# An attention and feed-forward kernel on one core: tail buffers laid over what the last pair of heads has done with, and the first weight loads, conversions and one output split moved into its last ten steps

## The edit

Four things are changed, and the amount of work stays the same.

- **Layout.** Buffers in on-chip memory are put in another order, early and late ones, so that `o_hi`, `o_lo`, `w_int`, the scales and `w_flt` lie over what the last pair has done with by its step 38 to 46 (the tokens, the query weights, the unrotated queries, the tables). `x_res` and `sdown` lie over what it uses to its end.
- **SP.** In the last pair the transfers 0 to 7 of the gate and up weights are issued one by one behind the transposing transfers of steps 38 to 45. Transfers 8 to 11 and the scales follow after step 47, then `x_res` and `sdown` behind the waits for the last exponential and maximum. The waits for the last six transposing transfers, `gmap_ok` and `w_split` are gone.
- **DVE.** `to_float(0)`, `(1)` and `(2)` stand behind the low halves of steps 43, 44 and 45, `o_lo` of q = 0 behind that of step 46, and `to_float(3)` behind the loop, ahead of `o_lo` of q = 1. `to_float(4)` moves from q = 7 to q = 5, and `to_float(5)` from behind q = 7 to q = 6, right behind `invert`.
- **ACT and PE.** ACT makes `o_hi` of q = 0 in step 44, behind the exponential of step 45. PE starts `attend(0)` once the exponential of step 45 is made, and waits for the last one at q = 1, between `add_values` and `turn_gate_up(0)`.

```
@@ -229,25 +229,25 @@
+        o_hi = sl("o_hi", [P, 4, 512], F32R)
+        o_lo = sl("o_lo", [P, 4, 512], F32R)
         w_int = sl("w_int", [P, 4, HID], I32)
-        sdown = sl("sdown", [P, D], F32)
-        x_res = sl("x_res", [P, 4, D], F32)
-        w_flt = sl("w_flt", [P, 4, HID], F32)
...
+        w_flt = sl("w_flt", [P, 4, HID], F32)
...
+        sdown = sl("sdown", [P, D], F32)
+        x_res = sl("x_res", [P, 4, D], F32)
...
+            def load_gate_up(t):
+                w, n = (wq_gate, wq_up)[t // HT], t // 2
+                rows = min(P, HID - t % HT * P)
+                sp.dma_start(w_int[0:rows, n % 4, t % 2 * D:(t % 2 + 1) * D],
+                             w[t % HT * P:t % HT * P + rows, :]).then_inc(s[f"wint_in{n % 4}"], 16)
...
+                    elif p == PAIRS - 1 and STEPS - 10 <= k < STEPS - 2:
+                        if k == STEPS - 10:
+                            sp.wait_ge(s["projected"], PAIRS * UNITS)
+                            sp.wait_ge(s["q_lo_ok"], PAIRS * UNITS)
+                            sp.wait_ge(s["roped"], PAIRS * UNITS)
+                        load_gate_up(k - (STEPS - 10))
+
+            sp.wait_ge(s["gmapped"], PAIRS + 1)
+            sp.wait_ge(s["wflt_ok"], 1)
+            load_gate_up(8)
+            load_gate_up(9)
+            load_scales()
+            sp.wait_ge(s["wflt_ok"], 2)
+            load_gate_up(10)
+            load_gate_up(11)
             sp.wait_ge(s["exped"], PAIRS * STEPS)
             sp.wait_ge(s["maxed"], PAIRS * STEPS)
-            sp.wait_ge(s["q_lo_ok"], PAIRS * UNITS)
-            sp.wait_ge(s["roped"], PAIRS * UNITS)
-            sp.wait_ge(s["gmap_ok"], PAIRS)
-            sp.wait_ge(s["w_split"], PAIRS)
...
+            sp.dma_start(x_res[:, :, :], x_v[0]).then_inc(s["xres_in"], 16)
+            sp.dma_start(sdown[:, :], s_down.partition_broadcast(P)).then_inc(s["scales_in"], 16)
...
-            pe.wait_ge(s["exped"], PAIRS * STEPS)
-            pe.wait_ge(s["maxed"], PAIRS * STEPS)
-
+            pe.wait_ge(s["exped"], PAIRS * STEPS - 2)
...
+                if q == 1:
+                    pe.wait_ge(s["exped"], PAIRS * STEPS)
...
+                    if p == PAIRS - 1 and k == STEPS - 4:
+                        act.wait_ge(s["projected"], PAIRS * UNITS)
+                        high_out(0, out_T[:, 0, 0:512], 1)
...
+                    if p == PAIRS - 1 and STEPS - 5 <= k < STEPS - 2:
+                        to_float(k - (STEPS - 5))
+                    if p == PAIRS - 1 and k == STEPS - 2:
+                        low_out(0)
+            dve.wait_ge(s["gmapped"], PAIRS + 1)
+            to_float(3)
...
             for q in range(PAIRS):
-                dve.wait_ge(s["o_hi_ok"], q + 1)
-                dve.tensor_tensor(o_lo[:, q % 4], out_T[:, q, 0:512], o_hi[:, q % 4].bitcast(F32), ALU.subtract)\
-                    .then_inc(s["o_lo_ok"], 1)
-                if q >= 3:
-                    to_float(q - 3)
+                if q:
+                    low_out(q)
                 if q >= 4:
                     low_up_gate(q - 4)
+                if q == 5:
+                    to_float(4)
                 if q == 6:
                     invert(LAST, 1)
-            to_float(5)
+                    to_float(5)
```

More of the change, by code:

```diff
@@ L343, in turn, with load_scales @@
                 sp.dma_start_transpose(probT[:, a:a + w, :], split_of(g, 2)).then_inc(s[f"turned{g % TURN_SEMS}"], 16)
+            def load_gate_up(t):
[3 more added lines that the diff above has]
+                             w[t % HT * P:t % HT * P + rows, :]).then_inc(s[f"wint_in{n % 4}"], 16)
+            def load_scales():
+                for scale, tile in ((s_gate, sgate), (s_up, sup)):
+                    with nc.allow_non_contiguous_dma(reason="704 scales, once"):
+                        sp.dma_start(tile[:, 0:HT - 1], scale[0:(HT - 1) * P].rearrange("(t p) -> p t", p=P))\
+                            .then_inc(s["scales_in"], 16)
+                    sp.dma_start(tile[0:HTAIL, HT - 1:HT], scale[(HT - 1) * P:HID].rearrange("(p a) -> p a", a=1))\
+                        .then_inc(s["scales_in"], 16)
             for p in range(PAIRS):
@@ L354, in _ @@
                         load_value_weights(p, k - 4)
-            for g in range(PAIRS * STEPS - TURN_SEMS, PAIRS * STEPS):
-                sp.wait_ge(s[f"turned{g % TURN_SEMS}"], turned_in(g))
+                    elif p == PAIRS - 1 and STEPS - 10 <= k < STEPS - 2:
[4 more added lines that the diff above has]
+                        load_gate_up(k - (STEPS - 10))
@@ L387, in _ @@
+            sp.dma_start(x_res[:, :, :], x_v[0]).then_inc(s["xres_in"], 16)
+            sp.dma_start(sdown[:, :], s_down.partition_broadcast(P)).then_inc(s["scales_in"], 16)
+            n = 12
             for a in range(KT):
@@ L1080, in take_side, with high_out @@
                     take_turned(pair, p * UNITS + j, j % UNITS)
+            def high_out(q, tokens, used):
+                act.wait_ge(s["o_used"], used)
+                copy(o_hi[:, q % 4], tokens).then_inc(s["o_hi_ok"], 1)
             LATER = ("project", "turn_out", "turn_wo", "value_map")
@@ L1096, in _ @@
                             take_side(p, k, what, j)
-            def high_out(q, tokens, used):
-                act.wait_ge(s["o_used"], used)
-                copy(o_hi[:, q % 4], tokens).then_inc(s["o_hi_ok"], 1)
+                    if p == PAIRS - 1 and k == STEPS - 4:
+                        act.wait_ge(s["projected"], PAIRS * UNITS)
+                        high_out(0, out_T[:, 0, 0:512], 1)
             def take_attended(c):
@@ L1328, in _, with to_float, low_out @@
             low_keys(3)
+            def to_float(n):
+                dve.wait_ge(s[f"wint_in{n % 4}"], 32 if n < 4 else 64 if n < 6 else 48)
+                if n >= 4:
+                    dve.wait_ge(s["fw_psum"], n - 3)
+                parts = [(P, 0, HID)] if n >= 6 else [(P, 0, D), (HTAIL, D, 2 * D)] if n % 3 == 2 else [(P, 0, 2 * D)]
+                for rows, c0, c1 in parts:
+                    m = dve.tensor_scalar(w_flt[0:rows, n % 4, c0:c1], w_int[0:rows, n % 4, c0:c1],
+                                          -ZERO_POINT, None, ALU.add)
+                m.then_inc(s["wflt_ok"], 1)
+            def low_out(q):
+                dve.wait_ge(s["o_hi_ok"], q + 1)
+                dve.tensor_tensor(o_lo[:, q % 4], out_T[:, q, 0:512], o_hi[:, q % 4].bitcast(F32), ALU.subtract)\
+                    .then_inc(s["o_lo_ok"], 1)
             for p in range(PAIRS):
@@ L1351, in _ @@
                             take_absorbed(p + 2)
-            def to_float(n):
-                dve.wait_ge(s[f"wint_in{n % 4}"], 32 if n < 4 else 64 if n < 6 else 48)
-                if n >= 4:
-                    dve.wait_ge(s["fw_psum"], n - 3)
-                parts = [(P, 0, HID)] if n >= 6 else [(P, 0, D), (HTAIL, D, 2 * D)] if n % 3 == 2 else [(P, 0, 2 * D)]
-                for rows, c0, c1 in parts:
-                    m = dve.tensor_scalar(w_flt[0:rows, n % 4, c0:c1], w_int[0:rows, n % 4, c0:c1],
-                                          -ZERO_POINT, None, ALU.add)
-                m.then_inc(s["wflt_ok"], 1)
+                    if p == PAIRS - 1 and STEPS - 5 <= k < STEPS - 2:
[4 more added lines that the diff above has]
+            to_float(3)
             def low_up_gate(n):
```

48 lines of the change are left out of this document (13 added, 35 removed).

## The computation

```
q = (x @ wq.T).reshape(B, S, N_HEADS, QK_HEAD)
...
scores = (jnp.einsum('bshc,btc->bsht', q_lat, kv_cache) + jnp.einsum('bshr,btr->bsht', q_pe, k_pe)) * SCALE
...
attn = jax.nn.softmax(scores, axis=-1)
out_lat = jnp.einsum('bsht,btc->bshc', attn, kv_cache)
out = jnp.einsum('bshc,hdc->bshd', out_lat, wkv_b_h[:, NOPE:])
return out.reshape(B, S, N_HEADS * VDIM) @ wo.T
...
    W = (wq.astype(jnp.float32) - ZERO_POINT) * scale[:, None]
    return jnp.einsum('bsd,hd->bsh', x, W)
gate = jax.nn.silu(gate)
up = _qlinear(x, wq_up, s_up)
return _qlinear(gate * up, wq_down, s_down)
...
x = x + _layernorm(_L0_attn_ref(_layernorm(x, axis=-1), ...), axis=-1)
x = x + _layernorm(_L0_ffn_ref(_layernorm(x, axis=-1), ...), axis=-1)
```

## Baseline

| what | value |
|---|---|
| median of three runs | 1058.49 us (1054.72 to 1062.39) |
| the profiled execution, device time | 1054.72 us |
| its span, first to last instruction | 1052.9 us |
| TensorE's mean granted clock | 0.982 of full |
| busy: PE, DVE, ACT, POOL | 981.0, 882.3, 796.3, 586.7 us |

### One profiled run, no edit

One profiled execution on the slowest core, in us unless ns is written; L12 is line 12 of the kernel. 1 busy time (PEld: TensorE's weight loads), 2 busy tenths in 40 slices (PEclk: granted clock), 3 DMA queues, 4 the chain that ended last, 5 costly groups with the idle time before them and its releaser, 6 DMA issues.

```text
span 1052.9 us, 28143 instructions
## 1 busy us (share of the span) xinstructions
PE 981.0 (93%) x10846; PEld 844.9 (80%) x10846; DVE 882.3 (84%) x1667; ACT 796.3 (76%) x1222; POOL 586.7 (56%) x974
## 2 busy tenths in 40 slices
PE   4669999999999999999999999999999977999997
PEld 3458988898889888988888898889888855787775
DVE  5669998998999889989998998999899976656674
ACT  1359989999999999989998999999999954233221
POOL 4445565566566556755665566556556764456522
PEclk9789999999999999999999999999999989999998
DMA  5039999998999999999998999999999972000100
GB/s 123 0 80 193 201 182 170 219 186 170 204 195 186 177 194 203 179 187 186 211 178 184 204 191 177 177 209 191 179 190 188 189 180 69 1 21 20 41 21 21
DMA packets 594195, 159.99 MB, mean 152 GB/s; under 512 B 580881, under 2 KB 593809, under 8 KB 594065
## 3 DMA queue, kind: packets, MB, share of 16 engines
q1 hardware_dynamic: 594064, 158.23, 78.4%
HBM read 13.47 MB, written 2.10 MB: 15 GB/s over the span
## 4 chain that ended last, share of the span: by engine, by line
PE 62%; DVE 24%; POOL 5%; issue 5%; DMA 2%; ACT 1%; POOLq 0%; SPq 0%; DVEq 0%; ACTq 0%
PE scores L724 9%; PE scores L726 8%; PE scores L725 8%; DVE prob L1314 8%; DVE scores L1306 6%; PE latent L748 5%; PE shared L640 4%; PE latent L750 4%; PE latent L749 4%; PE shared L641 3%; PE shared L642 3%; PE scores L640 3%; DVE negmax L1309 3%; PE scores L641 2%; PE scores L642 2%
## 5 line engine op out<-in xcount | busy, mean ns | idle before, releaser
L1314 DVE TENSOR_TENSOR prob<-prob 128x640 f16<-128x640 f32 (+7 forms) x384 | 373.9, 974 | 0.7 <-ACT prob L984 0.7
L1035 ACT ACTIVATE prob<-scores,negmax 128x640 f32<-128x640 f32 (+7 forms) x384 | 330.8, 861 | 26.8 <-DVE negmax L1309 16.0
L984 ACT ACTIVATE prob<-prob 128x640 f16<-128x640 f32 (+7 forms) x384 | 309.8, 807 | 25.0
L724 PE MATMUL scores<-kT_hi,q_hi 128*128 128x512 f32 (+2 forms) x688 | 271.9, 395 | 3.0 <-DVE kT_lo L1251 3.0
L1306 DVE CUSTOM_DVE_ANT_0 scores<-scores,mask 128x640 f32<-128x640 f32 (+7 forms) x256 | 219.5, 858 | 49.8 <-PE scores L726 49.8
L748 PE MATMUL latent<-v_hi,probT 128*128 128x65 f16 x2176 | 243.4, 197 | 6.2 <-ACT raw_out L984 3.4
L748 PEld LDWEIGHTS latent<-v_hi,probT 128*128 128x128 f16 x2176 | 196.8, 97 | 54.6 <-issue 31.5
L726 PE MATMUL scores<-kT_hi,q_lo 128*128 128x512 f32 (+2 forms) x688 | 240.2, 349 | 0.0
L749 PE MATMUL latent<-v_lo,probT 128*128 128x64 f16 x2176 | 239.9, 192 | 0.0
L725 PE MATMUL scores<-kT_lo,q_hi 128*128 128x512 f32 (+2 forms) x688 | 239.0, 347 | 0.0
L750 PE MATMUL latent<-v_hi,probT 128*128 128x65 f16 x2176 | 238.5, 193 | 0.0
(11 more groups left out here) (189 smaller groups left out, 1817.8 us busy)
## 6 DMA issues: line engine op xcount, KB each, us to landing
probT<-prob SPq DMA_TRANSPOSE x384, 3.7
out_T<-L_attn_x SPq DMA_DIRECT2D x4, 512.0 KB, 3.9
wqn<-L_attn_wq SPq DMA_DIRECT2D x8, 256.0 KB, 3.3
wo_sb<-L_attn_wo SPq DMA_DIRECT2D x16, 128.0 KB, 3.0
x_res<-L_attn_x SPq DMA_DIRECT2D x4, 512.0 KB, 4.0
out<-result SPq DMA_DIRECT2D x8, 256.0 KB, 2.1
wqr<-L_attn_wq SPq DMA_DIRECT2D x16, 64.0 KB, 2.8
w_int<-L_ffn_wq_down SPq DMA_DIRECT2D x2, 352.0 KB, 5.0
```

The costliest lines, as they stand in the source:

```text
L724: pe.matmul(dst, qh, kh, start=True, stop=False)
L984: return act.activation(dst, src, ACT.Copy, **kw)
L1035: act.activation(prob[:, k % PROB_SLOTS, 0:w], scores[:, k % SCORE_SLOTS, st["first"]:st["first"] + w], ACT.Exp, bias=negmax[:, r, part:pa ...
L1314: dve.tensor_tensor(split_of(n, 1), prob[:, k % PROB_SLOTS, 0:w], split_of(n, 0), ALU.subtract)\
```

## Expected

PE was taken to bound the seam between its waits. Savings of 2.2 us at turn_gate_up(0) and 2.9 us at turn_gate_up(5) sum to 5.1: 1058.5 - 5.1 = 1053.4 us, range 1047.5 to 1059.1 us.

## Measured

The edit hardly moved the run time (-0.34%).

| | before | after |
|---|---|---|
| median of the comparison (20 runs each) | 1055.6 us (1052.67 to 1063.02) | 1052.62 us (1050.12 to 1055.7) |
| ratio after to before | | 0.9966, 95% interval 0.9952 to 0.998 |
| the profiled execution, device time | 1054.72 us | 1051.46 us |
| its span | 1052.9 us | 1049.7 us |
| mean granted clock | 0.982 | 0.982 |

The ratio is a saving of 3.6 us (2.1 to 5.1); 5.1 was forecast.

The account below looks back on a forecast made before the run.

Parts of the forecast that it names:

- What bounds the seam: Between attention and tail, PE is the bound from turn_gate_up(0) to the end of add_values(47), between waits of 2.64 and 2.57 us.
- The second saving: At turn_gate_up(5): floats of piece 4 ready, new PE wait of 1.2 us for piece 3's low part; 2.9 us saved.
- The first saving: At turn_gate_up(0): the wait of 2.64 us goes, 0.4 returns as a wait for o_lo of q = 1; 2.2 us saved.
- The order: On DVE, conversions ahead of o_lo: attend(0) starts no earlier, and o_lo of q = 1 makes PE wait 0.4 us.
- The price of a conversion: On DVE, to_float(0) and (1) counted at 0.43 us; the 0.62 us price beside POOL would add 0.4 us.
- the forecast's third mechanism: On DVE, each of four conversions waits for one POOL instruction of 0.75 us; 4.1 us saved, within a rival of chance 0.25.
- ACT's list at most 0.4 us later: At step 46, to_float(0) delays the maximum, so all of ACT's list comes 0.4 us later; more would refute the prediction.
- The transposed steps cost nothing: In SP's queue, transposed steps come up to 2 us later, but PE wants them later still, so nothing is lost.
- late loads, blocked conversions or a cold clock: Rival at the seam: late load 7, cold attend(7) or POOL-blocked conversions leave 3.3, 3.9 or 4.1 us saved; chance 0.25.
- The forecast's case: At the seam, both savings come, 2.2 and 2.9 us, 5.1 us in all; chance 0.45.
- No stall: Rival: loads land 2.5 us after issue, SP pushes less, turn_gate_up(0) comes at about 859.2; 7.2 us saved; chance 0.15.
- The signs named: Profile signs: no PE idle ahead of turn_gate_up(0) and (4), DVE load waits of 1.2 and 0.8 us, attend(0) about unmoved.

Follow-up runs that it names:

- e3: Changed kernel with loads 0 to 7 behind the transposing transfers of steps 33 to 40 instead of 38 to 45; 1050.11 us, ratio 0.9938.
- e8: e4 with attend of pair 0, o_hi and o_lo of pairs 0 and 1 earlier, last low parts ahead of invert, first conversions later; 1045.89 us, ratio 0.9896.
- e1: Kernel before with only to_float(4) moved ahead of invert at q = 6 and to_float(5) right behind it; 1053.16 us, ratio 0.9969.
- e2: Changed kernel with to_float(4) and to_float(5) put back to their old places; 1053.16 us, ratio 0.9971.
- e6: Kernel before with the change's layout and loads, but the old order of DVE, ACT and PE; 1051.17 us, ratio 0.9956.
- e4: Changed kernel with to_float(2) and to_float(3) behind the third and fourth o_lo, loads unmoved; 1049.57 us, ratio 0.9926.
- e9: e6 with loads 4 to 7 issued behind step 47 instead of among the steps; 1052.56 us, ratio 0.9965.
- e7: e6 with the edit of e1 added; 1050.71 us, ratio 0.9945.
- e10: Kernel before, unchanged, timed against itself; 1058.09 us, ratio 1.002.
- e11: Same kernel as e5, timed again against the kernel before; 1057.0 us, ratio 0.9998.
- e5: Kernel before with only the buffers' new places, no instruction moved; 1054.84 us, ratio 0.9976.

## Review

### Why the prediction was right and wrong

- **What bounds the seam**: right. PE is the bound between its waits, and each us that a wait lost came out at T. At `lstats` it did so too where PE kept its clock and DVE its data: e3 lost 1.0 us to the clock, and e8 1.8 us to DVE's wait and a blocked conversion.
- **The second saving, 2.9 us**: right in mechanism, 2.62 us in size (T + 3.55 against T + 6.17). `turn_gate_up(4)` found its floats, the new wait was 1.49 us for 1.2, with the releaser named. e1 shows it alone: 2.66 us and a ratio of 0.9969.
- **The first saving, 2.2 us**: wrong; 0 in the profile of after, 0.44 in e2. The failed step is SP's: that there is room behind the transfer of step 41 and that only the loads behind steps 43 and 44 push the queue, at 0.66 us each. The missing 2.28 us at `turn_gate_up(0)`, term by term: load 7 left SP 1.8 us later than forecast (S + 8.84 for 7.0). That is load 4: the sum had given it nothing ahead of step 43, where the loads before it had used up the room (0.88 us before, none now), so that it costs 0.67 with the gap; it took 1.28 more than 0.57, about the 1.83 that the earlier trace rows has as the worst, and step 43's transfer gave 0.19 back (1.93 for 2.12). Load 7 then landed in 2.3 us instead of 3.0, which gives 0.65 back. `to_float(3)` took 0.81 for 0.43 us and the `o_lo` behind it some 0.15 more than counted. That puts `attend(1)` 1.76 us late, and the cold clock over its first matmuls adds 0.5.
- **The order**: the prediction saw that `o_lo` of q = 1 would wait for load 7 and priced it at 0.4 us, but did not ask what the loads bring with DVE's old order. That is 3.1 us (e6), more than the 2.2 forecast. The conversions of pieces 2 and 3, whose loads come late, took away what the early loads gave: e4 moves only these two and has 3.4 us at T. Inside the steps they are harmless once the loads are early enough (e3).
- **The price of a conversion**: the row with POOL idle (0.43) was taken and the one beside POOL (0.62) named but left; 0.68, 0.83 and 0.81 was measured, each time with a POOL instruction under way, and the price is what is left of that one, plus 0.28. The row of 0.62 fits this too: POOL's `norm_out` ran from 874.89 to 875.66 there, and the conversion ended at 875.94. In e6 the same sum gives 0.68 and 0.95, as measured; in e8, where one came up at 854.17 ahead of POOL's next, at 854.27, it took 0.41. The Trainium skill (SBUF — State Buffer, "Who interferes with whom") has the shared port pair as an exclusive lock; the traces agree, with those 0.28 to 0.29 us behind the end of POOL's instruction. Of the forecast's third mechanism, one whole POOL instruction for each conversion, the kind was right and the length too great: the addition was 0.25 to 0.4 us in after.
- **ACT's list at most 0.4 us later**: it came 0.66 us later (`add_values(42)` at S + 5.84 against 5.18), by the same dearer conversions, and in after this lies inside the wait for the loads.
- **The transposed steps cost nothing**: right in after, where PE waited for none of them. e3 shows where that ends.
- **The rivals**: the first half came nearest to "late loads, blocked conversions or a cold clock", but mostly by other ways than the rival named. Load 7 was late because it left SP late, while it landed faster than forecast; the cold matmuls were in `attend(1)`, while `attend(7)` behind the new idle time stayed at the upper level (granted clock 1.00 from 877 to 880 us); only the conversions beside POOL went its way in kind. The whole came out at 2.62 us in the profiles and 3.6 by the ratio, where that rival had 3.3 to 4.1; that the 3.6 falls inside is luck in part. The forecast's case had 0.45 and this one 0.25. "No stall" is out: its premise, load 5 in time, fell.
- **The signs named**: PE idle ahead of neither `turn_gate_up(0)` nor `(4)`, as forecast. DVE waited 2.13 and 0.74 us for transfers where 1.2 and 0.8 were forecast, and `attend(0)`, which was to stay where it was, came 1.8 us later.
- **The rest of the kernel as before**: right; 167.98 us behind `lstats` against 168.93, inside the scatter.

What stays open: whether the ratio of 0.9966 holds 1 us more than the profiles (3.6 against 2.6 us). One pair of profiles catches the clock only once at each wait. An estimate from all of them: the five that keep the first wait have T at S + 26.3 on average, 0.7 us behind after and 1.2 behind e2; the seven that keep the second have `turn_gate_up(5)` at T + 5.67 on average, 2.1 us behind after. That makes 2.8 to 3.3 us, inside the interval of the ratio (2.1 to 5.1), but it rests on few profiles. It also says that the first half is worth something on average, through the clock and not through the step that was forecast. By what the DMA engines hold up an issue was not shown.

### What to carry to other kernels

A load moved early and a use moved early are two edits: move the load first, and leave the use behind everything that does not need it, since a conversion that waits for a late transfer holds back all that is queued behind it. Where transfers are put among others in one queue, count the push of every one of them up to the place that matters, and carry the worst issue on record beside the median: load 4 took 1.85 us, and the earlier trace rows had 1.83. A DMA share near 1 does not tell by itself; from 840 to 845 us it is 1.06 in after, and the loads there took 0.52 to 0.58 us. Before believing a ratio of 0.3%, time the kernel against itself, and count marks from a common event of the traces.

### What the runs showed of the hardware

- **A conversion waits for the POOL instruction under way.** It ended 0.28 to 0.29 us behind that one in after, e6 and the row of 0.62 before. POOL loses time beside DVE too: its `part_out` took 0.61 us in after, and 1.34 in e4, where it came up 0.22 us behind the start of a conversion with an `o_lo` next on DVE (below). How much of this is the conversion's was not shown, as `part_out` took 0.94 us in the kernel before with `o_lo` alone beside it.

```profile
857.96 1.34 POOL L502 TENSOR_TENSOR part_out<-raw_out,factor 128x256 f32<-128x256 f32 x1
```

- **With early loads under way, one issue of SP is slow.** The issue of step 43's transfer of 16 blocks took 2.08 to 2.16 us in the kernels without early loads, and 2.72 to 3.96 with them (e2, e3, e4, e6, e9). In after, e7 and e8 the load ahead of it took 1.85 to 2.06 us for its usual 0.57, and the transfer then 1.77 to 1.93. The wait falls on whichever of the two comes up; the other loads of after kept 0.52 to 0.59 us. One load of e3, at 838.10, took 1.69 us in the same way.
- **The same idle time, and the clock falls or not.** Behind 1.49 us the clock held in after and fell in e3. PE waits 2.56 or 2.57 us ahead of `turn_gate_up(4)` in seven profiles. Behind it `turn_gate_up(4)` took 1.02 to 1.11 us (before, e2, e9, e10, e11), or 0.66 (e5, e6), and `turn_gate_up(5)` came at T + 5.9 to 6.2, or at T + 4.6. What PE had done ahead of it was nearly the same. PE's timelines of e2 and of e6:

```profile
875.07 1.05 PE L919 MATMUL scores<-ident,w_flt 128*128 128x128 f32 x4 [2.56 <-DVE w_flt L1343]
```

```profile
872.78 0.66 PE L919 MATMUL scores<-ident,w_flt 128*128 128x128 f32 x4 [2.56 <-DVE w_flt L1341]
```

So the same wait costs 1.5 us more in some executions than in others, the same program included (e5 and e11), which is half of what this change brings.
